# The last dense pass of a four-layer graph network: VectorE's order within a tick

### What is the reference?

```python
xc = x[row]
xn = x[col]
h = relu(xc @ W1[:d] + xn @ W1[d:] + b1)
mask = sigmoid(h @ W2 + b2)[:, 0]
seg_sum = segment_sum(mask, row)
w = mask / (seg_sum[row] + 1e-09)
agg = segment_sum(w[:, None] * xn, row)
deg = segment_sum(ones_like(mask), row)
out_emb = where((deg > 0)[:, None], 0.5 * x + 0.5 * agg, x)
y = relu(out_emb @ Wl + bl)
...
x = layernorm(x + y)      # mean and variance of each row
```

### What was edited?

In `dense3`, VectorE's loop over ticks takes `y` of unit t - 4 as the first thing in tick t. Before, it came after the degrees of unit t, the row sums of unit t - 7, the inverse of unit t and `emb` of unit t - 1, and ahead of the scaling of unit t - 7. Operations, operands and waits are the same.

```diff
         def _(dve):
             for t in range(U + 8):
+                if 0 <= t - 4 < U:
+                    u = t - 4
+                    n = rows_of(u)
+                    dve.wait_ge(*z_mm.at(u + 1))
+                    if u >= 2:
+                        dve.wait_ge(*y_turned.at(u - 1))
+                    nc.vector.scalar_tensor_tensor(y[u % 2][0:n, :, :], wide(zp[0:n, :]), 0.0, xs[u % 8][0:n, :, :],
+                                                   ALU.max, ALU.add).then_inc(*y_part.up())
                 if t < U:
                     n = rows_of(t)
                     dve.wait_ge(*tb_in.at(t))
...
                     nc.vector.tensor_tensor(emb[u % 2][0:n, :, :], part[u % 2][0:n, :, :], kept[u % 2][0:n, :, :], ALU.add
                                             ).then_inc(*emb_done.up())
-                if 0 <= t - 4 < U:
-                    u = t - 4
-                    n = rows_of(u)
-                    dve.wait_ge(*z_mm.at(u + 1))
-                    if u >= 2:
-                        dve.wait_ge(*y_turned.at(u - 1))
-                    nc.vector.scalar_tensor_tensor(y[u % 2][0:n, :, :], wide(zp[0:n, :]), 0.0, xs[u % 8][0:n, :, :],
-                                                   ALU.max, ALU.add).then_inc(*y_part.up())
                 if 0 <= t - 7 < U:
                     u = t - 7
```

### What did one profiled run look like?

How to read it: one execution, slowest core, us unless ns; L and a number is a source line. 1 busy time by engine, 2 the same in 40 slices (tenths; PEclk the granted TensorE clock), 3 DMA queues, 4 the chain that set the end, 5 groups by cost and what they waited for, 6 DMA issues and landing times. The chain is left out here.

```text
span 3312.8 us, 37920 instructions
## 1 busy us (share of the span) xinstructions
PE 2110.8 (64%) x14181; PEld 1883.5 (57%) x14181; DVE 1485.1 (45%) x2454; ACT 842.0 (25%) x1388; POOL 1702.5 (51%) x1188
## 2 busy tenths in 40 slices
PE   3991433978873445675677769994445436666665
PEld 3880322547773445575577769993434326666665
DVE  4550111864441121598455538882111125555554
ACT  0120111742220000464000025652111112222222
POOL 4644886000005778565577744445777764333331
PEclk9995766989996666898899989997677667777777
DMA  5999433968875653797566558753333344444431
GB/s 168 353 328 354 68 56 54 379 266 304 309 263 190 154 152 62 283 388 273 163 167 172 129 166 281 276 205 80 61 61 58 55 126 135 135 135 135 135 107 56
DMA packets 224308, 599.92 MB, mean 181 GB/s; under 512 B 33412, under 2 KB 88020, under 8 KB 215680
## 3 DMA queue, kind: packets, MB, share of 16 engines
q1 hardware_dynamic: 148992, 532.84, 44.7%
q0 software_dynamic: 75136, 64.66, 13.3%
HBM read 337.29 MB, written 260.09 MB: 180 GB/s over the span
## 5 line engine op out<-in xcount | busy, mean ns | idle before, releaser
L319 POOL DMA_INDIRECT table<-e_sums,all_lidx_src x294 | 467.2, 1589 | 176.7 <-issue 83.5
L290 PE MATMUL pair<-e_msg,e_same 128*128 128x132 f32 (+2 forms) x1944 | 316.1, 332 | 44.1 <-issue 39.1
L290 PEld LDWEIGHTS pair<-e_msg,e_same 128*128 128x128 f32 (+1 forms) x1944 | 305.1, 244 | 60.7 <-issue 58.1
L789 POOL DMA_INDIRECT e_gx<-x,all_ids_dst x98 | 96.6, 986 | 469.9 <-POOLq L547 440.3
L1023 DVE TENSOR_REDUCE d_ss<-d_sq 128x8 f32<-128x1024 f32 (+1 forms) x147 | 178.6, 1215 | 317.8 <-ACT d_sq L1016 317.8
L1385 POOL TENSOR_TENSOR d_kept<-d_xs,d_keep 128x1024 f32<-128x1024 f32 (+1 forms) x49 | 134.8, 2752 | 325.1 <-DVE d_inv L1464 325.1
L257 DVE SCALAR_TENSOR_TENSOR e_same<-e_krow,all_key_src,all_mask 128x128 f32<-128x128 f32 (+4 forms) x294 | 142.2, 542 | 177.4 <-PE pair L290 99.1
L1236 POOL TENSOR_TENSOR d_part<-d_tb,d_inv 128x1024 f32<-128x1024 f32 (+1 forms) x49 | 133.8, 2732 | 153.5 <-DVE d_inv L1309 153.5
L1067 PEld LDWEIGHTS pair<-all_w_self,d_xf 128*128 128x128 f32 (+1 forms) x1568 | 207.0, 192 | 7.2
L1067 PE MATMUL pair<-all_w_self,d_xf 128*128 128x128 f32 (+1 forms) x1568 | 207.7, 276 | 0.0
L302 ACT COPY e_sums<-pair 128x264 f32<-128x264 f32 (+1 forms) x196 | 64.6, 380 | 535.8 <-PE pair L290 517.9
(11 more groups left out here) (192 smaller groups left out, 4810.0 us busy)
## 6 DMA issues: line engine op xcount, KB each, us to landing
table<-all_zero SPq DMA_DIRECT2D x66, 1188.0 KB
d_tb<-table SPq DMA_DIRECT2D x144, 528.0 KB, 5.7
x<-d_xo SPq DMA_DIRECT2D x144, 512.0 KB, 3.7
d_xs<-x SPq DMA_DIRECT2D x144, 512.0 KB, 5.1
e_xt<-in_xt SPq DMA_DIRECT2D x49, 512.0 KB, 7.5
d_xt<-in_xt SPq DMA_DIRECT2D x49, 512.0 KB, 5.4
table<-e_z SPq DMA_DIRECT2D x48, 512.0 KB, 5.2
d_tb<-table SPq DMA_DIRECT2D x48, 512.0 KB, 5.7
```

The lines of the kernel that those rows point to most:

```text
L290: last = nc.tensor.matmul(m.bank[j // 2][0:n, (j % 2) * w:(j % 2) * w + w], self.same[g % 2][0:sizes[i], i, j * P:j * P + n], self.msg[g % ...
L319: pool.indirect_dma_start(out=self.table[:, :], out_offset=index(self.lidx[0:n, c:c + 1]), in_=self.sums[g % self.depth][0:n, j, :], in_of ...
L789: pool.indirect_dma_start(out=gx[g % 4][0:n, j, :], out_offset=None, in_=m.x[layer][:, :], in_offset=ids_at(ids, g, j, n)).then_inc(*gx_in ...
```

### What were the times without the change?

| | |
|---|---|
| median of 3 runs | 3309.36 us (3302.26 to 3316.78) |
| the profiled execution's own time | 3314.87 us |
| its span in the profile | 3312.8 us |
| mean granted TensorE clock | 0.82 |
| busy over the span | TensorE 64%, VectorE 45%, ScalarE 25%, GpSimd 51% |

### Did it help?

Faster: a run takes 8.0% less time than it did.

The changed kernel took 3046.33 us (median, 3039.61 to 3052.55), against 3310.4 us before in the same comparison: a ratio of 0.9203, 95% interval 0.9174 to 0.9232, or 264 us less. The profiled execution took 3048.42 us, with a span of 3046.4 us and a mean granted clock of 0.842.

What follows compares the result with a forecast made beforehand. It took a loop of waits through y, no engine full, to set the 11.9 us tick: 129 us from the shorter wait, 193 us in all at full clock; with most of the clock given back 3135 us, range 3095 to 3190.

Steps and rivals of the forecast that it cites:

- y behind the sums sets the tick: Last dense pass: y, queued behind square and sum, frees zp late; TensorE idles 3.99 us, 183 us over 46 ticks.
- Next in line is ef: Wl product: with y first, it waits for ScalarE's ef copy, starting at 3006.1 instead of 3008.90, 2.8 us a tick.
- the shorter wait: TensorE's wait for y before the wl product: 2.8 us a tick less, times 46 about 129 us.
- the loop of 7.7 us: Last pass at clock 1.00: centring 1.8, square and ef copy 2.1, wl product 2.7, turn of y 1.05 us.
- The shorter idle gives clock back: TensorE in the last pass: less idle lifts the clock from 0.79 towards 1.00; with the wait, 4.2 us a tick.
- 193 us: Last pass: whole saving at full clock, shorter wait included, from 4.2 us a tick less.
- VectorE still fits: VectorE in the last pass: its operations, 6.8 us a tick with their stalls, still fit the 7.7 us loop.
- The way to no gain: VectorE's degrees reading stalls and delays emb until TensorE waits: tick near 12 us, about 3310 us; within 0.5% 0.04.

### Why was the prediction right in its direction and too small in its size?

Forecast were 3135 us, in a range from 3095 to 3190; measured were 3046.33, 264 us saved instead of 174. The main cause is the one that was named: y stood behind the square and the row sums of an older unit, in a loop that TensorE had to wait out in every tick. With y ahead of them TensorE's waits for y fell from 183.1 to 8.4 us, and its clock rose as well.

- **y behind the sums sets the tick: right.** With y left behind the degrees, the inverse and emb, but the row sums moved behind y, the kernel took 3046.7 us, as with the change itself (3046.33): what counts is the order of y and the sums.
- **Next in line is ef, the copy of the turned emb, which ScalarE makes only after the square: wrong, and the step that failed.** The forecast let the wl product (TensorE's product with Wl, which reads ef) start in the old timeline at 3006.1, when that copy ended, instead of 3008.90, and so counted 2.8 us a tick for the shorter wait, 129 us in all. But in tick t the wl product takes unit t - 3, while the copy made in that tick is of unit t - 2: its own ef is a tick old. After the change the product starts 0.9 us before the copy ends, and with the copy done twice the kernel took 3044.87 us, no change. The shorter wait gave 3.8 us a tick, 174.7 us by the waits' totals. The same false link stands in the loop of 7.7 us that the forecast drew at full clock, as 2.1 us for the square and the copy of ef between centring and the wl product; measured from the end of centring (2894.21) to the wl product (2895.29) are 1.1 us, for the rest of the turn of emb and 0.2 us of waiting for y.
- **The shorter idle gives clock back: right, but sized too small.** The granted clock went from 0.79 to 1.00. TensorE's work in a tick fell by it from 7.9 to 5.9 us, 2.0 us for each of 46 ticks or about 93 us; with the 174.7 us of the wait that is about 268 us, against 266 us by which the span shrank. With the old order kept, but TensorE's idle time filled with 15 spare products a tick, the clock was 1.00 as well and the kernel took 3221.18 us, 88.5 us less: so the clock gives about as much without the shorter wait. The forecast had allowed 64 us at most (193 less 129), mainly because it took 2.7 us for the wl product at full clock, which no run shows; the trace after shows 2.21 (2895.29 to 2897.50). From its 193 us it then went down to 174 by taking only most of the clock, where the pass ran at full clock throughout the stretch measured. Of the 89 us that it fell short, about 46 are the wait, 25 the size of the clock's part, and the rest this last step. The Trainium skill, "TensorE: Matmul & The Clock Gate", section "Loop structure matters more than you think", says that the loop nest decides whether the products stay warm, and shows a loop with a long wait for a transfer ahead of each product as one in which they run cold. By that rule, the trace agrees, though the wait here is for VectorE: 0.79 with a wait of 3.99 us in a tick, 1.00 without.
- **VectorE still fits: right, but with nothing left.** VectorE's operations, 6.8 us a tick by their summed durations, overlap a little and fill the tick of 6.1 us to the full: 150.00 of 150 us busy. What sets this tick is a loop that the forecast did not draw: VectorE's inverse, GpSimd's two products (2.77 and 1.89 us, the first beside VectorE's emb), VectorE's first reading of the degrees, which ends only with the second of them, the row sums, and the inverse again. With y moved behind the readings of the degrees, the first reading ended with the first of the two products, took 0.73 us instead of 1.45, and the tick was 5.87 us with TensorE busy 228.3 of 230 us; that kernel took 3035.91 us, with an interval of the ratio that overlaps the change's.
- **The way to no gain did not come about, but came nearer than the forecast's sum shows.** The fear was that the reading of the degrees would stall and push emb out until TensorE waited for it. The reading did stall, for 1.45 us, but emb was made 1.2 us before TensorE turned it (2898.99 and 2900.16); in the kernel before it had 7.7 us to spare (3007.62 and 3015.27).

The Trainium skill, "SBUF — State Buffer", section "SBUF: two separate sides", says that a VectorE operation that runs in a two-port mode, or that has two operands from SBUF beside a GpSimd operation that reads SBUF, shares a port pair with GpSimd: whichever starts first holds it for its whole instruction, and the other waits. By that rule, the trace agrees: the first reading of the degrees takes 1.45 us when it is issued beside GpSimd's second product, and ends 0.03 us behind it; it takes 0.16 us with the row sums moved last, where it runs between two products of GpSimd. That this reading, which has one operand from SBUF, runs in a two-port mode is not shown by any run.

### What carries over to other kernels?

In a software pipeline where every engine works through its units in a fixed order, ask of each step not only what it needs but whose older work it queues behind; a short step that frees a single buffer belongs ahead of a step that waits for another engine. Before drawing the new loop, write down for every operand which tick made it: an operand that is a tick old has that tick to spare, and taking it for a link that holds the loop cost this forecast about half of the 89 us by which it fell short. Where removing a wait also lifts the granted clock, size both, and take the full-clock durations from a stretch that ran at full clock.

### What did the runs show of the hardware?

- A reading of 8 values per partition took 0.16 us alone, 1.45 us when it came up beside a GpSimd product of 1.89 us, and 0.73 us when it came up 0.70 us before the end of the first of two GpSimd products (2.77 and 1.89 us) that follow each other at once: it ended 0.03 us after the first and did not wait for the second.
- GpSimd's first product, 128x1024 in fp32, took 1.89 us in the first unit of the pass after the change (at 2717.19), where no emb runs beside it, and 2.77 us where VectorE's emb had started 0.16 us before it (2897.98 and 2897.82).
- Filling TensorE's idle time with spare work is worth 2.8% here by the clock alone (ratio 0.9720), and turns to a loss of 0.4% (ratio 1.0037) when the filling outlasts the wait: 3.51 us against 6.42 us of spare products.
- A product of two 128x128 fp32 matrices counts as two instructions in the trace; 15 of them took 3.51 us at full clock, 0.23 us each.
